# Normed groups and moments of the last blocks, spread in another way over the block

**Profile.** How to read it: one execution, slowest core, us unless ns; L and a number is a source line. 1 busy time by engine, 2 the same in 40 slices (tenths; PEclk the granted TensorE clock), 3 DMA queues, 4 the chain that set the end, 5 groups by cost and what they waited for, 6 DMA issues and landing times.

```text
span 1000.3 us, 25270 instructions
## 1 busy us (share of the span) xinstructions
PE 975.2 (97%) x8054; PEld 798.4 (80%) x8054; DVE 562.6 (56%) x1411; ACT 509.3 (51%) x1250; POOL 545.3 (55%) x513
## 2 busy tenths in 40 slices
PE   9998999999999999999999999999999999999986
PEld 4665666688887888888788878788888887888865
DVE  4998687745544455554545545444454554445776
ACT  3776354355454554554445545444554554544556
POOL 4554027758633238624864025086898860885881
PEclk9999999999999999999999999999999999999999
DMA  6959024364442333353334214229864881895683
GB/s 228 247 139 179 1 60 131 92 180 130 154 118 77 104 90 97 97 170 99 101 96 143 48 48 132 54 53 195 116 96 81 127 120 44 124 133 83 96 163 109
DMA packets 168050, 113.85 MB, mean 114 GB/s; under 512 B 113596, under 2 KB 160191, under 8 KB 166848
## 3 DMA queue, kind: packets, MB, share of 16 engines
q0 software_dynamic: 29808, 58.37, 27.9%
q1 hardware_dynamic: 115888, 33.15, 15.8%
q10 hardware_dynamic: 22304, 21.76, 6.4%
HBM read 47.09 MB, written 43.12 MB: 90 GB/s over the span
## 4 chain that ended last, share of the span: by engine, by line
PE 79%; POOL 6%; DVE 6%; issue 3%; DMA 3%; ACT 1%; SPq 1%; ACTq 0%; DVEq 0%; POOLq 0%
PE psA L1063 49%; PE psB L1094 19%; PE psA L1011 5%; POOL y_sum L754 3%; POOL rows_by_place L690 2%; DMA rows_by_place<-y_rows,place 2%; PE psB L1097 2%; DVE g_lo L1495 1%; PE psC L1045 1%; PE psA L1094 1%; SPq L516 1%; DVE g_hi L1495 1%; DVE psC L1485 1%; PE psB L1024 1%; DMA y_sum<-rows_by_place,place 1%
## 5 line engine op out<-in xcount | busy, mean ns | idle before, releaser
L869 ACT ACTIVATE sil<-psA 128x256 f32<-128x256 f32 (+1 forms) x456 | 178.8, 399 | 287.3 <-PE psA L1063 266.9
L1485 DVE SCALAR_TENSOR_TENSOR g<-psA,sil 128x256 f32<-128x256 f32 (+1 forms) x160 | 71.9, 450 | 307.0 <-ACT sil L869 306.5
L754 POOL DMA_INDIRECT y_sum<-rows_by_place,place x128 | 200.1, 1563 | 81.3 <-issue 37.7
L1063 PE MATMUL psA<-xb_odd,work 128*128 128x256 f16 x1980 | 221.1, 273 | 0.3 <-issue 0.2
L1063 PEld LDWEIGHTS psA<-xb_odd,work 128*128 128x128 f16 x1980 | 193.3, 98 | 23.7 <-issue 1.3
L1094 PE MATMUL psB<-work,g_hi 128*128 128x256 f16 x1260 | 211.4, 273 | 0.2
L1063 PE MATMUL psA<-xb,work 128*128 128x256 f16 x1782 | 199.0, 273 | 3.9 <-DMA row_weights<-rows_by_place 1.7
L1063 PEld LDWEIGHTS psA<-xb,work 128*128 128x128 f16 x1782 | 173.6, 98 | 26.1 <-issue 6.2
L1485 DVE SCALAR_TENSOR_TENSOR psC<-psA,sil 128x256 f32<-128x256 f32 (+3 forms) x296 | 133.1, 449 | 82.7 <-ACT sil L869 77.8
L1094 PE MATMUL psB<-work,g_lo 128*128 128x256 f16 x630 | 171.7, 273 | 0.0
L701 POOL DMA_INDIRECT rows_by_place<-y_rows,place x96 | 94.9, 988 | 136.6 <-DMA rows_by_place<-y_rows,place 121.8
(11 more groups left out here) (176 smaller groups left out, 1031.9 us busy)
## 6 DMA issues: line engine op xcount, KB each, us to landing
stage<-wpack POOLq DMA_DIRECT2D x9, 2176.0 KB, 9.0
rows_by_place<-eb ACTq DMA_DIRECT2D x57, 256.0 KB
work<-xT SPq DMA_DIRECT2D x7, 512.0 KB, 5.7
work<-half_beta SPq DMA_DIRECT2D x6, 512.0 KB, 4.7
work<-x_tok POOLq DMA_DIRECT2D x6, 512.0 KB, 6.9
rows_by_place<-eb ACTq DMA_DIRECT2D x6, 384.0 KB
rows_by_place<-zeros SPq DMA_DIRECT2D x1, 2112.0 KB, 13.1
rows_by_place<-y_rows,place POOLq DMA_INDIRECT x128, 2.5
```

What stands on the lines that cost most here:

```text
L754: pool.indirect_dma_start(out=y_sum[:, n, :], out_offset=None, in_=xs, in_offset=bass.IndirectOffsetOnAxis(ap=place[:, k, n:n + 1], axis=0 ...
L869: act.activation(sil[r0:r0 + n, c % SLOTS, 0:T], psA[0:n, chunk_bank(c, T), 0:T], ACT.Silu, scale=1.0 / (XS * WS)).then_inc(silu_ready, 1)
L1063: last = pe.matmul(dst, W[:, ws, k, ci, :], xb[slot][:, KD * xs_ + k, 0:T], start=(k == 0 and n == 0), stop=(k == KD - 1 and n == 2))
L1485: dve.scalar_tensor_tensor(gated_rows(g, c, 0, n, T), src, 1.0 / (XS * WS), sil[r0:r0 + n, c % SLOTS, 0:T], ALU.mult, ALU.mult).then_inc(g ...
```

**Old kernel.**

| what | value |
|---|---|
| time, median of 3 runs | 1002.87 us (1002.38 to 1006.61) |
| profiled execution, its own time | 1002.12 us |
| its span in the trace | 1000.3 us |
| TensorE busy | 975.2 us (97%) |
| VectorE busy | 562.6 us (56%) |
| ScalarE busy | 509.3 us (51%) |
| GpSimd busy | 545.3 us (55%) |
| TensorE busy, window 943.6 to 955.7 us | 11.08 of 12.10 us |
| TensorE busy, window 955.7 to 970.5 us | 11.49 of 14.80 us |
| TensorE busy, window 970.5 to 982.6 us | 11.06 of 12.10 us |
| TensorE busy, window 982.6 to 993.6 us | 10.95 of 11.00 us |

**Computes.**

```
x = _layernorm(x + ssm(x))                      # 4096 tokens (2 x 2048), D = 256
out = _swiglu(x, Ws1, Ws2, Ws3)                 # shared expert, H = 682: silu(x Ws1) * (x Ws2), then Ws3
eo  = swiglu of each of 8 experts, top 4 per token, weighted by the gate
x = _layernorm(x + out + sum(eo * weights))     # (v - mean) / sqrt(var + 1e-5), over D, no gain or bias
```

**Patch.** On ScalarE a lot's groups were spread evenly over five places in the block, ahead of the silu of chunks 1 to 5 (for 8 groups: 1, 2, 1, 2 and 2). Now one group stands ahead of the silu of each of chunks 2, 3 and 4, and all others of the lot behind the block's last high half, just ahead of the store. On VectorE the moments of all pairs of a lot stood behind the gated product of chunk 1, after a wait for the gather of the lot's last pair. Now the moments of one pair stand behind the gated product of each of chunks 1, 2, 3 (and 4), each after a wait for its own pair's gather only. The instructions themselves are the same.

```diff
--- before.py
+++ after.py
@@ -946,7 +946,9 @@
 
             stored = [0]
 
-            def norm_groups(lot, part, parts):
+            BESIDE = 3
+
+            def norm_groups(lot, part):
 
                 if part == 0 and lot >= POOL_LOT:
                     act.wait_ge(pool_lot_ready, lot - POOL_LOT + 1)
@@ -955,7 +957,7 @@
                 groups = list(enumerate(q * JB + j for q in FINISH[LOTS[lot]] for j in range(JB)))
                 if lot == len(LOTS) - 1:
                     groups = groups[:len(groups) // 2]
-                for a, n in groups[part * len(groups) // parts:(part + 1) * len(groups) // parts]:
+                for a, n in groups[part:part + 1] if part < BESIDE else groups[part:]:
                     act.activation(y[:, n, :], y[:, n, :], ACT.Identity,
                                    scale=nr[lot % 2][:, a:a + 1], bias=nb[lot % 2][:, a:a + 1])\
                         .then_inc(groups_normed, 1)
@@ -975,11 +977,14 @@
 
             for i in range(S2):
                 lot = LOTS.index(i - 2) if i - 2 in LOTS else None
-                ffn_block(r + SA + i, beside=None if lot is None else lambda c: norm_groups(lot, c, NC - 1))
+                ffn_block(r + SA + i, beside=None if lot is None else
+                          lambda c: norm_groups(lot, c - 1) if 1 <= c <= BESIDE else None)
                 if lot is not None:
+                    norm_groups(lot, BESIDE)
                     store(lot)
             for lot in [n for n, i in enumerate(LOTS) if i >= S2 - 2]:
-                norm_groups(lot, 0, 1)
+                for part in range(BESIDE + 1):
+                    norm_groups(lot, part)
                 store(lot)
             act.wait_ge(out_stored, 16 * stored[0])
 
@@ -1593,12 +1598,12 @@
 
             t = Tally(dve, norm_steps)
 
-            def moments(lot, pairs):
-
-                if lot > 1:
+            def moments(lot, pairs, part=0, parts=2 * JT):
+
+                if part == 0 and lot > 1:
 
                     dve.wait_ge(groups_normed, JB * sum(len(FINISH[i]) for i in LOTS[:lot - 1]))
-                for n, q in enumerate(pairs):
+                for n, q in list(enumerate(pairs))[part:part + parts]:
                     ins = dve.bn_stats(pair_stats(nstat[lot % 2], n), two_groups(y[:, q * JB:(q + 1) * JB, :]))
                 return ins
 
@@ -1642,16 +1647,19 @@
                 g = r + SA + i
                 lot = FINISH[i - 1] if i - 1 in LOTS else None
 
-                def moments_beside():
-                    gathered(max(ORDER.index(q) for q in lot))
-                    counted(dve, down_read, g + 1)
-                    ins = moments(LOTS.index(i - 1), lot)
+                def moments_beside(part):
+                    gathered(ORDER.index(lot[part]))
+                    if part == 0:
+                        counted(dve, down_read, g + 1)
+                    ins = moments(LOTS.index(i - 1), lot, part, 1)
+                    if part < len(lot) - 1:
+                        return
                     if LOTS.index(i - 1) == POOL_LOT:
                         ins.then_inc(pool_moments_ready, 1)
                     else:
                         t.add(ins)
 
-                ffn_block(g, beside=(lambda c: moments_beside() if c == 1 else None) if lot else None)
+                ffn_block(g, beside=(lambda c: moments_beside(c - 1) if 1 <= c <= len(lot) else None) if lot else None)
                 if lot and LOTS.index(i - 1) != POOL_LOT:
                     inverse(LOTS.index(i - 1), lot)
 
```

**Predicted.** TensorE bounds the kernel's end, waiting for VectorE's low halves: 6.8 us lost less 1.8 of allowances is 5.0, plus 0.2 from the last block. Forecast 997.7 us, 996.2 to 999.8 in 8 of 10 cases.

**After the run.** The kernel needs nearly the same time, 0.48% less.

The changed kernel takes 998.93 us (median of 10 runs, 996.29 to 1001.13), the kernel before 1002.79 us beside it (median of 10, 999.84 to 1006.61). The ratio is 0.9952, with a 95% interval of 0.9939 to 0.9966: about 4.8 us less, and 3.4 to 6.1 by the interval. The profiled execution of the changed kernel took 1001.13 us by its own time, 999.4 us of it in the span. It is the longest of the ten. The ten times fall into two groups of five, 996.29 to 997.88 and 999.99 to 1001.13 us; what sets them apart was not traced. All ratios and their intervals here compare fast executions; two of the twelve of the kernel with one wait per lot, 1270 and 3645 us, are slow ones and left out.

A forecast was written before the change was run, and what follows sets the result against it.

The forecast's parts named there:

- faster by more than 0.5%: Whole kernel: chance 0.54, against 0.42 for within 0.5% and 0.04 for slower.
- The mechanism: Last shared-expert blocks: TensorE's down products wait for low halves from VectorE; TensorE's own waits show 5.2 us.
- The size of the loss: Three blocks after an unwaiting one of 10.70 us: 1.37 + 4.02 + 1.45 = 6.8 us lost.
- The late last silu: ScalarE: two normed groups, 1.09 us, stand ahead of a block's last silu and help make low halves late.
- the gathers that land late: Block 5: 0.4 us allowed for a gathered pair that lands late.
- the later store: End of the kernel: 0.2 us allowed where the later store meets the last one.
- The term for VectorE's fuller chunks: One pair's moments (0.63 us) nearly fill a 1.3 us chunk; 0.4 us allowed in each of three blocks.
- the wait falls four chunks later: VectorE: splitting the moments by pair moves the wait for the last gathered pair four chunks later.
- 0.2 gained in the last block: Last block: its own late low halves give back 0.2 us more.
- The strongest way to the other side: Groups and store issue delay the next first silu; three blocks lose 2.5 us each, giving 1003.5 us; no own chance given.

The follow-up runs named there:

- the kernel with one wait per lot: Changed kernel, but the first pair's moments wait for the gather of the lot's last pair, moments still pair by pair; ratio 0.9983 to the kernel before.

**Why the prediction came out as it did.**

The prediction was 997.7 us with a range of 996.2 to 999.8, and faster by more than 0.5% as barely the likelier case. The kernel took 998.93 us, with a ratio of 0.9952 (0.9939 to 0.9966): inside the range, and so near the bound of 0.5% that the interval stands on both sides of it; by the ratio itself, 0.48% less, the likelier case just missed. The mechanism was right (low halves of VectorE that TensorE waits for), but two terms of the sum were wrong in opposite directions, so that the time lies as near as it does is in part luck.

Below, block 0 to block 6 are the last seven blocks of the shared expert, a block's length is from one run of up products to the next, and the tail is from block 0's first up product to the end; lengths and waits are those of one profiled execution of each kernel.

**The main cause of the gain is that VectorE takes a lot's moments pair by pair, each behind its own gather, so that the wait for the last pair no longer stands ahead of nearly all its work in the block.** In the kernel before, VectorE waited 2.72 us for that pair in block 4, behind chunk 1, and then took 2.50 us of moments ahead of the first low half, and TensorE waited for the low halves. With VectorE's part of the change alone the kernel took 998.86 us, a ratio of 0.9950 (0.9933 to 0.9968), the whole gain. With ScalarE's part alone the ratio was 0.9992 (0.9977 to 1.0008). With both parts, but a single wait for the last pair ahead of the first moments, it was 0.9983 (0.9968 to 0.9997), and VectorE waited 5.69 us there. Block 4 ended 8.2 us behind the landing of its last pair in the kernel before and 3.1 us behind it in the changed kernel. With the single wait, but the moments spread, it was 6.9 us. So where the wait stands matters most, and how the 0.7 us moments are packed is the smaller part (some 0.4 us with the wait left ahead, an estimate).

**The size of the loss was read rightly.** The prediction took a block without waits as 10.70 us and found 1.37, 4.02 and 1.45 us lost in blocks 3, 4 and 5, 6.8 in all. With the first two lots' stores held back until block 6 begins, the changed kernel took 10.69, 10.70 and 10.70 us for these blocks: all 6.8 us can be had, and the kernel then takes 995.56 us, a ratio of 0.9923 (0.9907 to 0.9939).

**The late last silu is real, but its gain is not in the result.** The prediction gave it a part of the loss. It is so in blocks 3 and 5: with the normed groups moved and the moments as before, both fell to 10.70 us, and with the moments changed and the groups as before they stayed at 11.89 and 11.64. But ScalarE's part alone made block 4 longer, from 14.72 to 16.81 us. The block began 1.4 us earlier and the gather landed 0.9 us later (51.6 after 50.7 us behind the tail's start), so VectorE's wait grew from 2.72 to 4.40 us. And TensorE, idle for 4.27 us, then ran at a granted clock of 0.50, the lower level, for 3.3 us, which cost about 0.8 us (an estimate from how late the next block followed VectorE's last low half). In the profiled executions of the kernel before and of the changed one the clock stayed full in these blocks, behind waits of at most 2.1 us.

**The step that was mis-sized is the gathers that land late.** The prediction allowed 0.4 us for this, in block 5 alone. The profiled execution lost 1.3 us in block 4 and 2.1 in block 5, 3.4 in all, behind waits of 0.84 and 2.49 us for a gathered pair. The prediction counted no delay of the gathers by the stores, and saw the later store only as a cost at the very end. But the five groups behind the last high half also put off the store behind them: the first one, 1 MB, went out 1.65 us behind block 4's start instead of 1.17 ahead of it, and met the gathers that the earlier blocks now need sooner. The second went out at 55.7 us behind the tail's start, and the last pair of block 5 landed at 63.9 us; with VectorE's part alone it went out at 53.8 us and that pair had landed by 61.9.

Without the first three stores the changed kernel lost nothing in these blocks (10.69 and 10.70 us) and its tail, from block 0's first up product to the end, fell from 85.0 to 81.6 us. Without the same stores the kernel with VectorE's part alone stayed at 84.3 after 84.2 us: its stores delayed gathers too (GpSimd waited 2.3 us for landed gathers, and not at all without the stores), but they go out earlier and its blocks need the pairs later, so no moment waited. So with no early store in either kernel the late groups are worth 84.3 - 81.6 = 2.7 us, and in the profiled execution the stores behind them cost 3.4, which is why both parts together measure like one. How much of the 3.4 is the later store and how much the sooner need, no run separates. An average execution may pay less: the profiled one is the longest of ten, with 3.7 us gained in the tail where the ratio gives 4.8, and the ratios with and without the three stores (0.9952 and 0.9931, intervals that overlap) differ by 2.1 us.

On the chip's side the rows show stores slowing gathers on another queue: GpSimd waited 2.9 us for landed gathers in the changed kernel, 0.4 without the stores and 0.3 with two of them sent later. By the Trainium skill, DMA: Bandwidth & Descriptors, section Queues, rings and completion order, each DMA engine takes turns between the queues that have work for it, packet by packet. The waits agree with that, though no row here shows the turns of one engine. The same page, section Issuing engines are not separate DMA queues, has transfers of all issuing engines on the same 16 DMA engines; by that, SyncE in ScalarE's place as the sender could win no bandwidth. No run here shows this by itself, as the one in which SyncE sent the stores also sent them later.

**The term for VectorE's fuller chunks was wrong.** The prediction allowed 0.4 us in each of three blocks, because moments, gated product and low half fill a chunk's 1.3 us. Blocks 3 to 5 without late gathers take 10.70 us: the term is zero. VectorE does run behind the up products, but a low half is only needed when the down products come to its chunk, and that leaves room. So 1.2 us too much stood here and 3.0 too little for the gathers. Of the 6.8 us lost, 3.4 came back in the profiled execution, and 0.3 more from the last up run to the end, which are the 3.7 us of its tail; the prediction had 5.2.

**Smaller points.** The prediction said that the wait falls four chunks later; for the last of four pairs it falls three later, behind chunk 4 instead of chunk 1. It allowed 0.2 us lost at the end and 0.2 gained in the last block; the part from the last up run to the end went from 17.7 to 17.4 us, so the later store did not cost what was allowed. The strongest way to the other side, a first silu held up by groups and store, did not come about: behind five groups and the store it began 2.85 us into block 4 (960.03 - 957.18), after 1.58 before, and no low half was late for it.

**What to carry to other kernels.**

When a wait for data is taken off the path, ask at what time the data lands, and what else uses the DMA engines at that time: a part that starts earlier only waits longer if its data do not come earlier, and a long wait of TensorE can cost some of its clock on top. Put the wait for each piece of data ahead of the work on that piece, not one wait for all ahead of the first. Where work is put off to a free place, look at what stands behind it in that engine's order; here it was a 1 MB store. Only with the first two stores sent later (the first by some 20 us against the tail's start, the second by some 10) did the move of the groups show its gain.

**What the runs showed of the hardware.**

A store on one queue delays gathers on another by some us. The pair that block 4's last moments need had landed by 50.4 us behind the tail's start without stores (its moments started then, with no wait), at 50.7 us in the kernel before, and at 51.7 us in the changed kernel; for the last pair of block 5 it was by 60.0 us without stores and 63.9 us in the changed kernel. Three groups in the gaps between silus take 0.58 to 0.61 us each, and five in one go 2.56 us, 0.51 each.

TensorE's granted clock fell to its lower level (1.2 GHz) in two profiled executions. With ScalarE's part alone TensorE stood idle for 4.27 us and went on, and the clock was 0.50 from 968.50 to 971.76 us. With one wait for the whole lot it stood idle for 3.51 us, went on for 0.8 us, stood idle for 0.44 us more, and the clock was 0.52 from 967.84 to 971.38 us. A product of 128x256 took 0.42 us there and 0.27 elsewhere. In the kernel before (longest wait 2.05 us) and in the changed one (1.45 us) it stayed at 1.00 in these blocks.
